# New instruction order for every engine in the expert stage and in attention

**Profiler page.** One profiled execution on the slowest core, in us unless ns is written; L12 is line 12 of the kernel. 1 busy time (PEld: TensorE's weight loads), 2 busy tenths in 40 slices (PEclk: granted clock), 3 DMA queues, 4 the chain that ended last, 5 costly groups with the idle time before them and its releaser, 6 DMA issues.

```text
span 323.1 us, 7290 instructions; the slowest of 8 cores (318.5 to 323.1 us)
## 1 busy us (share of the span) xinstructions
PE 293.0 (91%) x1970; PEld 273.8 (85%) x1970; DVE 233.6 (72%) x609; ACT 122.4 (38%) x282; POOL 166.1 (51%) x316
## 2 busy tenths in 40 slices
PE   8689999697767699999999999999999988999993
PEld 7678869697667599999999999999999967879872
DVE  1787568777759558778778778768786877786565
ACT  3367556632211412403412411420403167584351
POOL 3176677476568547557557546634603035453073
PEclk9998899799999789999999999999999999989997
DMA  6984950000000000000000000000000000000101
GB/s 152 296 275 89 277 222 7 0 0 2 2 1 2 0 3 0 3 1 0 2 3 0 4 1 0 2 3 0 2 2 2 0 2 2 0 32 3 36 0 65
DMA packets 5702, 12.06 MB, mean 37 GB/s; under 512 B 800, under 2 KB 2976, under 8 KB 5536
## 3 DMA queue, kind: packets, MB, share of 16 engines
q1 hardware_dynamic: 5664, 11.61, 12.2%
HBM read 10.56 MB, written 1.05 MB: 36 GB/s over the span
## 4 chain that ended last, share of the span: by engine, by line
PE 65%; DVE 13%; issue 10%; POOL 3%; DMA 3%; ACT 3%; SPq 1%; DVEq 1%; ACTq 0%; POOLq 0%
PE b_X L105 27%; PE b_F L105 16%; PE c_S L105 6%; PE c_Y L105 3%; DMA x<-x_in 3%; DVE b_acc L1324 2%; PE c_T L1803 2%; PE a_kvp L567 2%; PE c_T L105 2%; DVE x L1770 2%; PE a_misc L602 1%; DVE b_bn L1199 1%; PE b_F L1404 1%; PE a_qp L105 1%; POOL x L1679 1%
## 5 line engine op out<-in xcount | busy, mean ns | idle before, releaser
L105 PE MATMUL b_X<-w_lo,b_h2T_hi 128*128 128x384 f32 (+1 forms) x256 | 82.5, 322 | 7.8 <-DVE w_lo L1150 4.4
L105 PE MATMUL b_X<-w_hi,b_h2T_hi 128*128 128x384 f32 (+1 forms) x256 | 79.8, 312 | 0.0
L105 PE MATMUL b_X<-w_hi,b_h2T_lo 128*128 128x384 f32 (+1 forms) x256 | 79.7, 311 | 0.0
L1324 DVE SCALAR_TENSOR_TENSOR b_acc<-b_X,b_mask,b_acc 128x384 f32<-128x384 f32 x112 | 59.1, 544 | 21.5 <-PE b_X L105 15.9
L105 PEld LDWEIGHTS b_X<-w_lo,b_h2T_hi 128*128 128x128 f32 x256 | 48.8, 191 | 9.8 <-issue 9.4
L105 PEld LDWEIGHTS b_X<-w_hi,b_h2T_hi 128*128 128x128 f32 x256 | 48.8, 191 | 0.2
L105 PEld LDWEIGHTS b_X<-w_hi,b_h2T_lo 128*128 128x128 f32 x256 | 48.7, 190 | 0.0
L1679 POOL TENSOR_TENSOR x<-x,c_term 128x256 f32<-128x256 f32 x24 | 17.6, 735 | 26.0 <-ACT c_term L1719 23.7
L957 POOL TENSOR_SCALAR b_ve<-b_mv 128x2 f32<-128x2 f32 x24 | 5.4, 225 | 46.9 <-DVE b_mv L1208 46.2
L959 POOL TENSOR_TENSOR b_rstd<-b_ve,minus_half 128x2 f32<-128x2 f32 x24 | 17.8, 743 | 3.6
L105 PE MATMUL b_F<-fT_lo,gw_hi 128*128 128x256 f32 x56 | 16.0, 286 | 1.9 <-DVE fT_lo L1187 1.3
(11 more groups left out here) (294 smaller groups left out, 863.3 us busy)
## 6 DMA issues: line engine op xcount, KB each, us to landing
x<-x_in SPq DMA_DIRECT2D x3, 512.0 KB, 9.6
raw_early<-Wkvq SPq DMA_DIRECT2D x4, 384.0 KB, 21.8
w_raw<-Wkvq SPq DMA_DIRECT2D x4, 384.0 KB, 13.8
w_raw<-xT_in SPq DMA_DIRECT2D x2, 512.0 KB, 10.2
wo_raw<-Wo SPq DMA_DIRECT2D x1, 1024.0 KB, 5.8
out<-x SPq DMA_DIRECT2D x4, 256.0 KB, 2.5
a_xT<-xT_in SPq DMA_DIRECT2D x2, 256.0 KB, 4.3
x<-x_in SPq DMA_DIRECT2D x2, 256.0 KB, 6.5
```

Source lines behind the costliest of these rows:

```text
L105: last = eng.matmul(out, a, b, start=(begin and i == 0), stop=(end and i == n - 1))
L1324: dve.scalar_tensor_tensor(out=acc[:, b % 2, i, 0:w], in0=X[k % 4][:, 0:w], scalar=mask[:, b % 2, i, e:e + 1], in1=acc[:, b % 2, i, 0:w], ...
```

**Timings so far.**

| | before |
|---|---|
| median of 3 runs | 323.15 us (322.8 to 323.45) |
| the profiled execution | 324.59 us |
| its span on the slowest core, 4 | 323.1 us |
| spans of all cores | 318.5 to 323.1 us |
| mean granted TensorE clock, core 4 | 0.961 |
| busy share: PE, PEld, DVE, ACT, POOL | 91%, 85%, 72%, 38%, 51% |
| shares of the chain that ended last: PE, DVE, issue | 65%, 13%, 10% |

**Computes.**

```python
def layer(x):                                   # x: 4 x 2048 x 256, f32
    x = x + attn(layernorm(x))                  # linear attention, then an MLP, both with a layernorm
    x = x + ffn(layernorm(x))
def attn(x):
    q = heads(x @ Wq); Q = K = elu(q) + 1; V = q / L
    KV = sum_s K V;  Z = 1 / (Q . sum_s K + 1e-6)
    msg = (Q KV Z * L) @ Wm
    x = x + layernorm(msg, g1, b1)
    return x + layernorm(relu(msg @ W1) @ W2, g2, b2)
def ffn(h):                                     # 8 experts, D = 128
    logits = unit(h) @ unit(sim) - sigmoid(gates)
    m = (relu(logits) > 0), or the two largest where none is
    route = softmax(where(m, relu(logits), -1e9))
    q, k, v = (sum_e m[e] * (h @ proj[e]) for proj in (q_proj, k_proj, v_proj))
    a = softmax(causal(q @ k.T / sqrt(D))) @ v
    return sum_e (m * route)[e] * (a @ o_proj[e])
```

**Change tried.** Only the order of steps in the lists changes, and which list a block uses. The lists of block 0 (START), of the middle blocks (PLAN) and of blocks 6 and 7 (END) are rewritten for PE, DVE, ACT and POOL. Block 1 gets lists of its own (NEXT). In attention the four engines used to walk one common list, each taking the steps that it has; now each has its own. A step `out:p:r` on an engine that does not own that `r` does nothing. The steps themselves, their tiles, buffers and semaphores stay.

```diff
 PE_START = """hidden:0 hidden:1 message f_transpose+1 mlp:0 mlp:1 hidden+1:0 hidden+1:1 message+1 mlp+1:0 h2_transpose mlp+1:1
-    gate expert:0 expert:1 expert:2 expert:3 f_transpose+2 expert:4 expert:5 hidden+2:0 expert:6 hidden+2:1 expert:7
-    message+2 expert:8 expert:9 mlp+2:0 expert:10 h2_transpose+1 mlp+2:1 expert:11 gate+1 expert:12 expert:13
-    expert:14 f_transpose+3 expert:15"""
-PE_PLAN = """expert:0 hidden+2:0 hidden+2:1 expert:1 expert:2 qk_transpose-1 expert:3 expert:4 expert:5 message+2 mlp+2:0
-    h2_transpose+1 expert:6 expert:7 mlp+2:1 expert:8 gate+1 expert:9 expert:10 expert:11 f_transpose+3 expert:12
+    gate expert:0 f_transpose+2 expert:1 expert:2 expert:3 hidden+2:0 expert:4 hidden+2:1 message+2 expert:5
+    expert:6 expert:7 expert:8 mlp+2:0 mlp+2:1 expert:9 h2_transpose+1 expert:10 f_transpose+3 expert:11 expert:12
+    gate+1 expert:13 expert:14 expert:15"""
+PE_PLAN = """hidden+2:0 hidden+2:1 expert:0 expert:1 qk_transpose-1 expert:2 expert:3 expert:4 message+2 expert:5
+    h2_transpose+1 expert:6 mlp+2:0 mlp+2:1 expert:7 expert:8 gate+1 expert:9 expert:10 expert:11 expert:12
+    f_transpose+3 expert:13 expert:14 expert:15"""
+PE_NEXT = """hidden+2:0 expert:0 expert:1 hidden+2:1 expert:2 qk_transpose-1 expert:3 expert:4 expert:5 message+2 expert:6
+    expert:7 h2_transpose+1 expert:8 mlp+2:0 expert:9 mlp+2:1 expert:10 gate+1 expert:11 expert:12 f_transpose+3
     expert:13 expert:14 expert:15"""
-PE_END = """expert:0 hidden+2:0 expert:1 expert:2 hidden+2:1 expert:3 attend:4 attend:0 message+2 qk_transpose-1 attend:5
-    attend:1 expert:4 expert:5 expert:6 attend:6 mlp+2:0 mlp+2:1 h2_transpose+1 expert:7 expert:8 expert:9 gate+1
-    expert:10 attend:7 attend:8 attend:2 expert:11 expert:12 expert:13 expert:14 expert:15 attend:3 f_transpose+3"""
+PE_END = """attend:0 message+2 f_transpose+3 attend:4 attend:5 hidden+2:0 attend:1 expert:0 expert:1 expert:2 attend:6
+    expert:3 h2_transpose+1 expert:4 expert:5 expert:6 expert:7 attend:2 qk_transpose-1 mlp+2:1 expert:8 gate+1
+    attend:3 expert:9 expert:10 expert:11 attend:7 attend:8 mlp+2:0 expert:12 expert:13 expert:14 expert:15
+    hidden+2:1"""
...
-    f_low+1 low_weights+1 stats:1:0 stats:1:1 aggr:1 centre:0 centre:1 hidden_low+1:0 add:0 stats:2:0 add:1
-    stats:2:1 aggr:2 hidden_low+1:1 normal_x1 stats+1:0:0 stats+1:0:1 aggr+1:0 den+2:0 den+2:1 den+2:2 h2_low
-    stats+1:1:0 stats+1:1:1 aggr+1:1 logits router:1 router:2 router:3 router:4 router:5 router:6 low_weights+2
-    f_low+2 combine:2 combine:3 centre+1:0 low_weights+3 combine:4 centre+1:1 combine:5 add+1:0 stats+1:2:0
-    combine:6 hidden_low+2:0 add+1:1 stats+1:2:1 aggr+1:2 combine:7 low_weights+4 hidden_low+2:1 combine:8
...
+    f_low+1 stats:1:0 stats:1:1 low_weights+1 aggr:1 den+2:0 centre:0 centre:1 add:0 add:1 stats:2:0 stats:2:1
+    hidden_low+1:0 aggr:2 hidden_low+1:1 stats+1:0:0 stats+1:0:1 den+2:1 normal_x1 den+2:2 low_weights+2 h2_low
+    stats+1:1:0 stats+1:1:1 aggr+1:0 logits aggr+1:1 router:1 router:2 router:3 router:4 router:5 router:6 f_low+2
+    low_weights+3 low_weights+4 combine:2 combine:3 combine:4 centre+1:0 add+1:0 centre+1:1 stats+1:2:0
+    hidden_low+2:0 add+1:1 combine:5 stats+1:2:1 den+3:0 aggr+1:2 hidden_low+2:1 stats+2:0:0 den+3:1 combine:6
...
-                run(b, PE_END if b >= END else PE_PLAN, steps)
+                run(b, PE_NEXT if b == 1 else PE_END if b >= END else PE_PLAN, steps)
...
-ATTEND = """score:0 last_turn score:1 split:0 turn:0:0 score:2 turn:0:1 split:1 turn:0:2 exp:0 value:0:0 score:3 split:2 turn:0:3
...
-    value:1:11 turn:1:14 value:1:12 value:1:13 turn:1:15 out:2:0 out:2:1 value:1:14 out:2:2 value:1:15 out:2:3
-    out:2:4 keep:2 out:2:5 out:2:6 out:2:7 out:3:0 out:3:1 out:3:2 out:3:3 out:3:4 out:3:5 out:3:6 out:3:7"""
+PE_ATTEND = """score:0 last_turn turn:0:0 score:1 turn:0:1 turn:0:2 score:2 turn:0:3 value:0:0 turn:0:4 value:0:1 value:0:2
+    turn:0:5 score:3 turn:0:6 value:0:3 score:4 turn:0:7 value:0:4 score:5 score:6 value:0:5 value:0:6 value:0:7
...
+    value:1:13 turn:1:15 out:2:0 out:2:1 out:2:2 out:2:3 value:1:14 out:2:4 value:1:15 out:2:5 out:2:6 out:2:7
+    out:3:0 out:3:1 out:3:2 out:3:3 out:3:4 out:3:5 out:3:6 out:3:7"""
...
+ACT_ATTEND = """turn:0:0 turn:0:1 split:0 out:1:6 turn:0:2 out:0:0 split:1 out:0:4 turn:0:3 out:2:2 turn:0:4 exp:0 turn:0:5
+    exp:1 turn:0:6 out:0:6 exp:2 turn:0:7 out:0:7 split:2 split:3 keep:0 out:3:3 exp:3 exp:4 exp:5 exp:6 out:0:1
...
-            run(dict(score=score, last_turn=last_turn, turn=turn, value=value, out=out))
+            run(PE_ATTEND, dict(score=score, last_turn=last_turn, turn=turn, value=value, out=out))
```

More of the change, by code:

```diff
@@ L714 @@
-POOL_PLAN = """ksum_product+3 message_norm+2 scale_features+3 add_message+2 v_low-1:0 rstds+2:1 v_low-1:1 residual+4
+    f_low+1 stats:1:0 stats:1:1 low_weights+1 aggr:1 den+2:0 centre:0 centre:1 add:0 add:1 stats:2:0 stats:2:1
+    hidden_low+1:0 aggr:2 hidden_low+1:1 stats+1:0:0 stats+1:0:1 den+2:1 normal_x1 den+2:2 low_weights+2 h2_low
+    stats+1:1:0 stats+1:1:1 aggr+1:0 logits aggr+1:1 router:1 router:2 router:3 router:4 router:5 router:6 f_low+2
+    low_weights+3 low_weights+4 combine:2 combine:3 combine:4 centre+1:0 add+1:0 centre+1:1 stats+1:2:0
@@ new lines @@
+    hidden_low+2:0 add+1:1 combine:5 stats+1:2:1 den+3:0 aggr+1:2 hidden_low+2:1 stats+2:0:0 den+3:1 combine:6
+    den+3:2 combine:7 stats+2:0:1 aggr+2:0 combine:8 low_weights+5 low_weights+6 combine:9 stats+2:1:0 combine:10
+    stats+2:1:1 h2_low+1 combine:11 f_low+3 combine:12 aggr+2:1 logits+1 centre+2:0 centre+2:1 router+1:1 add+2:0
+    add+2:1 stats+2:2:0 stats+2:2:1 combine:13 aggr+2:2 combine:14 router+1:2 router+1:3 router+1:4 router+1:5
+    router+1:6 combine:15"""
+DVE_PLAN = """combine:2 qk_low-1 hidden_low+2:0 hidden_low+2:1 stats+2:0:0 stats+2:0:1 aggr+2:0 den+3:0 combine:3 den+3:1
+    combine:4 den+3:2 combine:5 h2_low+1 stats+2:1:0 combine:6 combine:7 stats+2:1:1 combine:8 aggr+2:1 logits+1
+    combine:9 centre+2:0 centre+2:1 combine:10 add+2:0 combine:11 add+2:1 f_low+3 stats+2:2:0 stats+2:2:1 combine:12
+    router+1:1 aggr+2:2 router+1:2 router+1:3 combine:13 combine:14 router+1:4 combine:15 router+1:5 router+1:6"""
@@ new lines @@
+DVE_NEXT = """combine:2 qk_low-1 combine:3 combine:4 hidden_low+2:0 hidden_low+2:1 stats+2:0:0 combine:5 stats+2:0:1 combine:6
+    aggr+2:0 combine:7 h2_low+1 den+3:0 den+3:1 den+3:2 combine:8 combine:9 stats+2:1:0 stats+2:1:1 combine:10
+    aggr+2:1 logits+1 centre+2:0 combine:11 add+2:0 centre+2:1 router+1:1 stats+2:2:0 f_low+3 add+2:1 stats+2:2:1
+    router+1:2 router+1:3 aggr+2:2 router+1:4 combine:12 router+1:5 combine:13 combine:14 combine:15 router+1:6"""
+DVE_END = """attend:0 centre+2:0 attend:4 combine:2 combine:3 combine:4 attend:5 stats+2:1:0 attend:1 add+2:0 stats+2:0:1
+    stats+2:2:1 h2_low+1 attend:6 aggr+2:2 combine:5 combine:6 f_low+3 combine:7 hidden_low+2:1 logits+1 den+3:2
+    router+1:1 combine:8 attend:2 combine:9 add+2:1 combine:10 attend:3 combine:11 attend:7 attend:8 combine:12
+    router+1:2 aggr+2:1 den+3:0 stats+2:1:1 router+1:3 router+1:4 den+3:1 hidden_low+2:0 aggr+2:0 qk_low-1
+    centre+2:1 router+1:5 combine:13 combine:14 combine:15 router+1:6 stats+2:2:0 stats+2:0:0"""
@@ new lines @@
+ACT_START = """base+1 high_weights+1 hidden_high:0 hidden_high:1 f_high+1 high_weights+2 high_weights+3 scale_message
+    high_weights+4 high_weights+5 hidden_high+1:0 hidden_high+1:1 h2_high f_high+2 normalise_message+1 begin:0
+    high_weights+6 gate_exp begin:1 hidden_high+2:0 high_weights+7 hidden_high+2:1 base+2 base+3 normalise_x1+1
+    h2_high+1 normalise_message+2 base+4 f_high+3 gate_exp+1 normalise_x1+2"""
+ACT_PLAN = """hidden_high+2:0 begin:0 v_high-1:0 qk_high-1 hidden_high+2:1 v_high-1:1 begin:1 h2_high+1 normalise_message+2
+    base+4 f_high+3 normalise_x1+2 gate_exp+1"""
@@ new lines @@
+ACT_NEXT = """begin:0 qk_high-1 begin:1 v_high-1:0 hidden_high+2:0 hidden_high+2:1 h2_high+1 normalise_message+2 f_high+3
+    v_high-1:1 base+4 gate_exp+1 normalise_x1+2"""
+ACT_END = """begin:0 normalise_x1+2 begin:1 attend:4 h2_high+1 attend:5 attend:0 normalise_message+2 v_high-1:0 attend:1
+    f_high+3 hidden_high+2:1 qk_high-1 attend:2 attend:6 attend:3 gate_exp+1 attend:7 v_high-1:1 attend:8
+    hidden_high+2:0"""
+POOL_START = """low_weights ksum_product+1 scale_features+1 residual rstds:0 ksum_product+2 add_first rstds:1 rstds:2 x1_norm
+    scale_features+2 message_norm+1 rstds+1:1 residual+1 add_message+1 ksum_product+3 low_weights+7 residual+2
+    residual+3 x1_normal+1 scale_features+3 message_norm+2 x1_norm+1 add_message+2 rstds+2:1 routing x1_normal+2
+    x1_norm+2 residual+4 routing+1"""
@@ L715 @@
+POOL_PLAN = """ksum_product+3 v_low-1:0 message_norm+2 scale_features+3 add_message+2 rstds+2:1 v_low-1:1 residual+4
     x1_normal+2 routing+1 x1_norm+2"""
```

(47 more changed lines are left out.)

**Estimate beforehand.** The prediction took TensorE to bound the middle of the kernel. It summed 323.15 - 1.8 (start) - 0.7 (entering attention) - 0.3 (tail) - 0.3 (block 1 and middle) = 320.0 us, range 316.0 to 324.5 us.

**Effect.** Change in run time: -4.6%.

The changed kernel took 308.59 us (median of 5, 307.5 to 309.9), the kernel before beside it 323.45 us (322.8 to 323.75): ratio 0.9539, with an interval of 0.9505 to 0.9572. It is 14.9 us faster. The range of the prediction ended at 316.0 us. In some executions of most kernels here the cores of one die ran at a lower granted clock and took some per cent longer; the ratios leave these out, the medians do not.

What follows compares the result with a forecast made beforehand.

Steps and rivals of the forecast that it cites:

- The start holds most of what is to be had: a net 1.8 us: Start of the expert stage, 60 to 120 us: TensorE idles 12.2 us; closing about 3 us of waits nets 1.8 us.
- The named waits: Expert stage start: experts wait 4.4 us for low parts of weight pieces, the gate 2.1 us for h2's low part.
- Each moved piece costs VectorE 1 us and comes back as a delay: Expert stage start: each moved weight piece takes VectorE about 1 us ahead of gate and mask, returning part of 3 us.
- No work goes away, so TensorE bounds the middle: Middle blocks: TensorE busy 19.56 of 20 us, no work removed, so only gaps of some 0.3 us each can close.
- 0.3 us for block 1 and the middle together: Block 1 and the middle blocks: a gain of 0.3 us in all.
- One list per engine: Attention: separate lists let exponentials, splits of Wo and subtractions stand where each engine wants them, 0.7 us.
- The granted clock: TensorE at 0.90 and 0.83 in two of three stretches from 60 to 120 us; more idling could lower it again.
- Entering attention, 0.7 us: Entry to attention: TensorE idles 2.4 us between 260 and 280 us, of which one list per engine gains 0.7 us.
- the tail, 0.3 us: Kernel end: 3.37 us of POOL additions; their output product moves ahead of a value step, gaining 0.3 us.
- The way to the other side: Low parts delay gate and combines, clock drops, last blocks wait for VectorE: 325.5 us; chance 0.24 of over 0.2% slower.

**Why the prediction was wrong: right place, a fifth of the size.**

**What made the kernel 14.9 us faster.** The main cause is the order of block 0 of the expert stage. With the new lists of block 0 alone the kernel took 314.0 us beside 323.2 us, 9.2 of the 14.9 us. In the order of before, each engine stood at the head of a fixed list for something that another engine did late in its own list: TensorE waited for low parts that VectorE makes, VectorE for copies of ScalarE, results of POOL and products of TensorE, ScalarE for POOL, POOL for VectorE. Cores that ran block 0 at the full granted clock took 32.5 us for it before and 25.4 us with the new lists, over the same matmuls, and TensorE's idle time in it fell from 7.6 to 1.7 us. The lists of blocks 1 to 5 alone gave 4.7 us (318.5 us beside 323.2), those of blocks 6 and 7 and attention alone 1.3 us (321.9 us).

**The start holds most of what is to be had: a net 1.8 us.** The place was right, and this was the step that failed by the most: block 0's lists gave 9.2 us. Of the 12.2 us that TensorE was idle from 60 to 120 us, the prediction took as removable only 3 us of the wait for low parts of weight pieces, and took 1.2 us back for what the moved pieces would cost VectorE. What the runs showed in its place is that nearly all of TensorE's idle time in block 0 could go, 5.9 of 7.6 us at full clock, and that it went with the order of four engines and not with the waits that have a name. With just the moves of the weight pieces that the prediction named, and ScalarE's copy of h2 ahead of the message, the kernel took 322.3 us beside 323.2, a ratio of 0.9976 with an interval of 0.9943 to 1.0008. The named waits closed for the most part (on core 3 from 4.9 and 2.1 us to 1.0 and none), and TensorE was idle for 7.0 us in place of 7.5: it now waited 2.5 us for a product of POOL, 1.8 us for a sum of VectorE and 1.4 us for a low part of the MLP. The 1.8 us is the very end of that interval, so as a forecast for those moves alone it can't be ruled out; as the price of the block it was a fifth.

**Each moved piece costs VectorE 1 us and comes back as a delay.** Each does take VectorE 0.95 us. But VectorE's busy time in the block was 23.0 us before and 22.7 us with the new lists of block 0, and of the delay nothing was left there: TensorE's only wait over 0.2 us is one of 1.7 us for a low part of the MLP. With the two moves alone it did come back, as the waits just named.

**No work goes away, so TensorE bounds the middle.** Right as far as it goes, and the gain of the middle was mis-sized: 0.3 us for block 1 and the middle together, in spite of the prediction's own estimate of some 0.3 us per block. The lists of blocks 1 to 5 alone gave 4.7 us. I looked at one stretch, 160 to 180 us, and did not look at block 1, which core 0 ran in 28.9 us with 24.5 us of TensorE busy. The stretch of 100 to 120 us held part of it, and I credited all of that to the start.

**One list per engine.** What block 0 gained is joint. With the new lists of VectorE, ScalarE and POOL but TensorE's old one the kernel took 323.1 us beside 323.1: nothing. VectorE then stood 6.5 us for the transposed features of block 3, which TensorE's old list made last. Moving TensorE's transposition of block 2's features forward beside those three lists gave 2.9 us (320.9 beside 323.8); the same move in the kernel before gave nothing (323.8 beside 323.8). In the middle blocks, too, TensorE's hidden products first and nothing else gave nothing (323.4 beside 323.1). The Trainium skill says in "Trainium Architecture — The Big Picture", section "Inside one NeuronCore", that each engine has its own instruction stream and that they synchronise only through semaphores; these runs agree, since VectorE stood 6.5 us at one step with sums behind it.

**The granted clock.** The prediction named it only as a danger. It is the obvious rival for the gain: on core 0 it was 0.90 over block 0, which means about 6.6 us, in two stretches, at 1.2 GHz in place of 2.4 (2 x 0.10 x 32.9 us), and 1.00 with block 0's new lists. If TensorE set the pace, that would be 3.3 of the 7.5 us. The cores of one execution settle it, since they run the same lists at different clocks. In the kernel before, cores at 0.90 took 32.8 to 32.9 us for block 0 and cores at 1.00 took 32.5 us: 0.3 us for both stretches. Products that nobody reads, put into TensorE's waits of the old order, left each core with one stretch or none, and the kernel took 323.6 us beside 323.1, not less. What a stretch costs depends on the order. With TensorE's old list beside the three new ones, cores at 0.90 took 35.0 us and the one at 1.00 took 32.8 us. In the changed kernel core 5 ran the block at 0.94 in 28.4 us and the others at 1.00 in 26.8 to 26.9 us, so there one stretch costs some 1.5 us, near half of its 3.4 us: TensorE, busy for 25.1 of 26.8 us, is close to setting the pace there.

**Entering attention, 0.7 us, and the tail, 0.3 us.** The sum of 1.0 us is near: the last two blocks and attention gave 1.3 us. This was in part luck, since it seems to have come from elsewhere. From the last expert product to the end core 0 took 62.6 us before and 62.2 after; TensorE still waits 1.3 us for the exponentials. At the tail the last six additions of POOL take 5.13 us before and 5.12 us after, and begin 9.6 and 9.5 us ahead of the end of the slowest core's span: the new order there brought nothing to speak of.

**The way to the other side,** that the last blocks make TensorE wait for VectorE, did not happen: in blocks 6 and 7 the profile after shows no wait of TensorE on core 0. Nor did the low parts of the weights delay the gate in block 0.

What stays open: which of the moves of the middle lists made the 4.7 us. The lists of the middle were tried whole, and with one step of TensorE's list moved, and nothing between. Nor is it shown which moves of block 0 are needed for the 9.2 us, only that TensorE's list and the other three are needed together.

**What to carry to other kernels.**

A wait that has a name on the busiest engine is the last link of a chain. Before putting a price on closing it, ask what the engine that it waits for was itself waiting for, and what comes next when the wait is gone: here two moves closed most of two waits of 4.9 and 2.1 us, and TensorE's idle time in the block fell only from 7.5 to 7.0 us. For the most that a new order can give, take all of TensorE's idle time in the stretch (7.6 us at full clock, of which 5.9 went) and not a named part of it. Steps in fixed lists per engine have to be moved together: two well-aimed moves gave 0.9 us, which is within the noise, three lists out of four and one step of the fourth gave nothing each, and all four lists gave 9.2 us. A low granted clock can be a sign of waits and cost next to nothing (0.3 us for 6.6 us at half clock in the old order) or near half its length (1.5 us for 3.4 us in the new). Cores of one execution that differ in it show which, before any run is made.

**What the runs showed of the hardware.**

The half clock came after short waits. In the kernel before, core 0, the gate waited 2.06 us, TensorE then ran eight products of 16 columns and waited 0.34 us more, and two microseconds after the gate's start the distance between products of 384 columns was 0.32 us in place of 0.18:

```profile
89.33 0.25 PE L1417 MATMUL b_F<-sn,b_h2T_lo 128*128 128x16 f32 x1 [2.06 <-DVE b_h2T_lo L1250]
...
90.95 0.34 PE L105 MATMUL b_X<-w_hi,b_h2T_hi 128*128 128x384 f32 x1
91.13 0.34 PE L105 MATMUL b_X<-w_hi,b_h2T_lo 128*128 128x384 f32 x1
...
91.56 0.52 PE L105 MATMUL b_X<-w_hi,b_h2T_hi 128*128 128x384 f32 x1
91.88 0.52 PE L105 MATMUL b_X<-w_hi,b_h2T_lo 128*128 128x384 f32 x1
```

The Trainium skill gives two levels of TensorE's clock, 1.2 and 2.4 GHz, in "TensorE: Matmul & The Clock Gate", section "What's actually happening"; the trace agrees, with a distance 1.8 times as long.

The same lists and the same waits do not bring it each time. In the kernel before, five of eight cores had both stretches in block 0, one had one and two had none. With block 0's new lists alone, a wait of 1.7 us in the block was followed by no such stretch on any core; in the changed kernel the same wait was followed by one on core 5 and on no other:

```profile
64.80:93.30 28.50, 26.73 (x191) 26.38 (x191) 25.72 (x68) 11.26 (x22) 24.56 (x35) 0.94 0.01 2
```
